# The combine stage with its keys, values and queries made ahead for all batches, in 64-row tiles, and with its row statistics on GpSimd

### Which function is being tuned?

```python
def _mha(q, k, v, Wq, bq, Wk, bk, Wv, bv, Wo, bo):      # q: tokens x, k = v: slots o
    qh = (q @ Wq + bq).reshape(Bq, Lq, H, dh)            # H = 16, dh = 8
    kh = (k @ Wk + bk).reshape(Bq, -1, H, dh)
    vh = (v @ Wv + bv).reshape(Bq, -1, H, dh)
    scores = jnp.einsum('bqhd,bkhd->bhqk', qh, kh) / jnp.asarray(np.sqrt(dh), q.dtype)
    attn = jax.nn.softmax(scores, axis=-1)
    out = jnp.einsum('bhqk,bkhd->bqhd', attn, vh).reshape(Bq, Lq, Dm)
    return out @ Wo + bo
...
out = _mha(x, o, o, c_Wq, c_bq, c_Wk, c_bk, c_Wv, c_bv, c_Wo, c_bo)
...
x = _layernorm(x + out, axis=-1)
```

### Which lines change?

Keys and values: `kb` and `vb` get 8 heads x 16 slots = 128 columns for all 16 batches, in two instructions each (batches 0 to 3, then 4 to 15), the keys by VectorE out of PSUM (their bias added by a matmul), the values by GpSimd. Rows 0 to 63 hold heads 0 to 7, rows 64 to 127 heads 8 to 15, and each matmul of scores or of values reads one half of the rows; both halves of the scores go to banks 2 and 3 of the same batch, so the scores of batch t wait for the subtraction of t-1. The queries of all batches are made in pairs in the middle stage and at its end in place of `keep_warm`, and are written over `x1T_all`. The layer norm's small operations on 128x2 elements go from VectorE to GpSimd.

```diff
+RT = 2
+HT = H // RT
+KR = P // RT
+EARLY_B = 4
...
-        ckT, cvT = (A_i.rearrange("p q c -> p (q c)")[:, k * B * S:(k + 1) * B * S].rearrange(
-            "p (b s) -> p b s", s=S) for k in range(2))
+        cvT = A_i.rearrange("p q c -> p (q c)")[:, 0:B * S].rearrange("p (b s) -> p b s", s=S)
+        kb, vb = (exp_sb.rearrange("p h f -> p (h f)")[:, k * B * HT * S:(k + 1) * B * HT * S].rearrange(
+            "p (b h s) -> p b h s", h=HT, s=S) for k in range(2))
...
-        kb = part_of([2, H, S])
-        vb = part_of([2, H, S])
...
-        cqT = part_of([2, N])
...
-        cp = part_of([2, 2, HS])
+        cp = part_of([2, RT, 2, P])
...
+        psum = ctx.enter_context(nc.psum_tensor("psum", [P, 8, 512], F32))
+        bank = [psum[:, i, :] for i in range(8)]
...
+            def queries(n):
+                wait(pe, c_q, n - 1)
+                for k in range(2):
+                    final = mm(bank[2 + n % 2][:, k * N:(k + 1) * N], slot("c_Wq"), x1T_all[:, 2 * n + k, :], start=True,
+                               stop=True)
+                final.then_inc(c_qps, 1)
             flat = "p s b -> p (s b)"
-            pe.wait_ge(d_o, 2)
             pe.wait_ge(s_res, B)
             pe.wait_ge(s_x1T, B)
+            queries(0)
+            pe.wait_ge(d_o, 2)
             mm(bank[0][:, 0:S * B], slot("d_Wo"), dOT[:, :, :].rearrange("p b s -> p s b"), start=True,
                stop=True).then_inc(e_pe, 1)
-            keep_warm(4)
+            queries(1)
             pe.wait_ge(e_chain, 1)
             mm(bank[1][:, 0:S * B], const("mean"), eo[:, :, :].rearrange(flat), start=True, stop=True).then_inc(e_pe, 1)
-            keep_warm(6)
+            queries(2)
             pe.wait_ge(e_chain, 3)
             for c in range(2):
                 final = mm(bank[1][:, c:c + 1], esq.rearrange(flat)[:, c * P:(c + 1) * P], const("mean")[:, 0:1],
                            start=True, stop=True)
             final.then_inc(e_pe, 1)
-            keep_warm(12)
+            queries(3)
+            queries(4)
             pe.wait_ge(e_chain, 5)
             pe.wait_ge(e_zero, 1)
             mm(bank[1][:, 0:S * B], ones_f[:, :], ediag.rearrange("p c n -> p (c n)"), start=True,
                stop=True).then_inc(e_pe, 1)
-            keep_warm(4)
+            queries(5)
             pe.wait_ge(e_chain, 7)
+            pe.wait_ge(c_q, 6)
             for p in range(2):
                 pe.wait_ge(l_exp[p], 16 * PAIRS)
@@ -764,43 +780,37 @@
                 down(g)
...
-            keep_warm(3)
+            mm(bank[0][:, 0:S * B], ident, slot("c_bk").to_broadcast([P, S * B]), start=True, stop=False)
+            queries(7)
             pe.wait_ge(e_chain, 9)
-            mm(bank[0][:, 0:S * B], slot("c_Wk"), eo2[:, :, :].rearrange("p s b -> p b s"), start=True, stop=True)
-            mm(bank[0][:, S * B:2 * S * B], slot("c_Wv"), eo2[:, :, :].rearrange("p s b -> p b s"), start=True,
+            mm(bank[0][:, 0:S * B], slot("c_Wk"), eo2[:, :, :].rearrange("p s b -> p b s"), start=False,
                stop=True).then_inc(e_pe, 1)
-
-            keep_warm(5)
-            pe.wait_ge(e_chain, 11)
+            mm(bank[1][:, 0:S * B], slot("c_Wv"), eo2[:, :, :].rearrange("p s b -> p b s"), start=True,
+               stop=True).then_inc(e_pe, 1)
+            pe.wait_ge(c_q, PAIRS)
             def combine(j, p, has):
                 t = 2 * j + p
                 if has(0):
-                    pe.wait_ge(c_q, t + 1)
-                    pe.wait_ge(c_kb, t + 1)
-                    wait(pe, c_sub, t - 1)
+                    if t in (0, EARLY_B):
+                        pe.wait_ge(c_kb, 1 + (t > 0))
+                    wait(pe, c_sub, t)
                     for h in range(2):
-                        final = mm(bank[2 + p][:, h * HS:(h + 1) * HS], cqT[:, p, h * P:(h + 1) * P],
-                                   kb[:, p, :, :].rearrange("p h s -> p (h s)"), start=True, stop=True)
-                    final.then_inc(c_sps, 1)
-                if has(1):
-                    queries(*later(j, p, 1), bank[0])
+                        for r in range(RT):
+                            rows = slice(r * KR, (r + 1) * KR)
+                            final = mm(bank[2 + r][:, h * P:(h + 1) * P],
+                                       x1T_all[rows, t, h * P:(h + 1) * P],
+                                       kb[rows, t, :, :].rearrange("p h s -> p (h s)"), start=True,
+                                       stop=True)
...
                             final = nc.tensor.transpose(bank[4 + p][:, c * N + h * P:c * N + (h + 1) * P],
-                                                        cp[:, p, h, c * P:(c + 1) * P], ident)
+                                                        cp[:, p, c, h, :], ident)
...
-                    pe.wait_ge(c_vb, t - 1)
+                    if t - 2 in (0, EARLY_B):
+                        pe.wait_ge(c_vb, 1 + (t > 2))
                     wait(pe, c_vo, t - 2)
-                    for c in range(2):
-                        final = mm(bank[1][:, c * D:(c + 1) * D],
-                                   vb[:, p, :, :].rearrange("p h s -> p (h s)")[:, c * P:(c + 1) * P],
-                                   slot("c_Wo"), start=True, stop=True)
-                    final.then_inc(c_vops, 1)
-            steps(pe, combine, 6, 2, 0, B + 3)
+                    for r in range(RT):
+                        rows = slice(r * KR, (r + 1) * KR)
+                        mm(bank[r][:, 0:D], vb[rows, t - 2, :, :].rearrange("p h s -> p (h s)"),
+                           slot_sb[rows, slot_at["c_Wo"]], start=True, stop=True).then_inc(c_vops, 1)
+            for t in range(B + 3):
...
+            def q_out(n):
+                act.wait_ge(c_qps, n + 1)
+                nc.scalar.activation(x1T_all[:, 2 * n:2 * n + 2, :].rearrange("p a n -> p (a n)"), bank[2 + n % 2][:, :],
+                                     ACT.Identity, bias=slot("c_bq")).then_inc(c_q, 1)
+            for n in range(6):
+                q_out(n)
...
+            for n in range(6, PAIRS):
+                q_out(n)
+            act.wait_ge(e_pe, 7)
+            nc.scalar.activation(cvT[:, :, :].rearrange("p b s -> p (b s)"), bank[1][:, 0:S * B], ACT.Identity,
+                                 bias=slot("c_bv")).then_inc(c_v, 1)
             def combine(j, p, has):
                 t = 2 * j + p
...
-                    act.wait_ge(c_vops, t - 1)
-                    nc.scalar.activation(vo[:, p, :, :].rearrange("p c d -> p (c d)"), bank[1][:, 0:2 * D],
-                                         ACT.Copy).then_inc(c_vo, 1)
+                    act.wait_ge(c_vops, RT * (t - 1))
+                    nc.scalar.activation(vo[:, p, :, :], psum[:, 0:RT, 0:D], ACT.Copy).then_inc(c_vo, 1)
...
-            mask = const("headmask").rearrange("p (h s) -> p h s", h=H)
-            pool.wait_ge(e_chain, 10)
-            def keys(j, p):
-                t = 2 * j + p
-                wait(pool, c_sps, t - 1)
-                tt(kb[:, p, :, :], ckT[:, bass.ds(t, 1), :].to_broadcast([P, H, S]), mask, ALU.mult).then_inc(c_kb, 1)
-            keys(0, 0)
-            pool.wait_ge(e_chain, 11)
+            pool.wait_ge(c_v, 1)
+            for b0, b1 in ((0, EARLY_B), (EARLY_B, B)):
+                tt(vb[:, b0:b1, :, :], cvT[:, b0:b1, :].unsqueeze(2).to_broadcast([P, b1 - b0, HT, S]),
+                   const("tilemask").unsqueeze(1).unsqueeze(3).to_broadcast([P, b1 - b0, HT, S]),
+                   ALU.mult).then_inc(c_vb, 1)
...
-                if has(1):
-                    keys(*later(j, p, 1))
...
-                    tt(vb[:, pb, :, :], cvT[:, bass.ds(2 * jb + pb, 1), :].to_broadcast([P, H, S]), mask,
-                       ALU.mult).then_inc(c_vb, 1)
                     pool.wait_ge(c_rec, t)
...
                 if has(-3):
                     _, pc = later(j, p, -3)
+                    pool.wait_ge(c_mv, t - 2)
+                    tt(cve[:, pc, :], cmv[:, pc, :, 1], eps_sb[:, :], ALU.add).then_inc(c_ve, 1)
+                    tt(cnmean[:, pc, :], cmv[:, pc, :, 0], minus_one[:, :], ALU.mult).then_inc(c_nmean, 1)
+                    wait(pool, c_y, t - 4)
                     pool.wait_ge(c_ve, t - 2)
-                    wait(pool, c_y, t - 4)
                     tt(crstd[:, pc, :], cve[:, pc, :], minus_half[:, :], ALU.pow).then_inc(c_rstd, 1)
+                    pool.wait_ge(c_nmean, t - 2)
+                    pool.wait_ge(c_rstd, t - 2)
+                    tt(cnb[:, pc, :], cnmean[:, pc, :], crstd[:, pc, :], ALU.mult).then_inc(c_nb, 1)
...
-                     ALU.add))
+            def keys(b0, b1):
+                heads = bank[0][:, b0 * S:b1 * S].rearrange("p (b s) -> p b s", s=S)
+                tt(kb[:, b0:b1, :, :], heads.unsqueeze(2).to_broadcast([P, b1 - b0, HT, S]),
+                   const("tilemask").unsqueeze(1).unsqueeze(3).to_broadcast([P, b1 - b0, HT, S]),
+                   ALU.mult).then_inc(c_kb, 1)
```

(99 more changed lines are left out.)

### What did one profiled run look like?

How to read it: one execution, slowest core, us unless ns; L and a number is a source line. 1 busy time by engine, 2 the same in 40 slices (tenths; PEclk the granted TensorE clock), 3 DMA queues, 4 the chain that set the end, 5 groups by cost and what they waited for, 6 DMA issues and landing times.

```text
span 319.2 us, 6957 instructions
## 1 busy us (share of the span) xinstructions
PE 284.7 (89%) x2033; PEld 245.6 (77%) x2033; DVE 255.0 (80%) x648; ACT 163.8 (51%) x389; POOL 181.1 (57%) x210
## 2 busy tenths in 40 slices
PE   1899899999999999999998799978898798888862
PEld 0757799999999999999997688854355687777751
DVE  2787899999989999899986657753562799999993
ACT  2221355555455555554545666760262556666644
POOL 2131788898888888988887200000102667777761
PEclk9999999999999999999999999999999999999998
DMA  7465014344333444343231036520000012112121
GB/s 240 158 170 220 0 33 150 142 127 147 109 99 127 142 148 143 120 148 120 74 119 43 10 100 196 166 84 0 2 2 0 0 50 64 60 60 65 66 86 49
DMA packets 18938, 30.64 MB, mean 96 GB/s; under 512 B 2467, under 2 KB 14886, under 8 KB 18918
## 3 DMA queue, kind: packets, MB, share of 16 engines
q1 hardware_dynamic: 18918, 30.39, 29.4%
HBM read 26.19 MB, written 4.20 MB: 95 GB/s over the span
## 4 chain that ended last, share of the span: by engine, by line
PE 68%; DVE 14%; issue 8%; POOL 5%; ACT 2%; DMA 1%; DVEq 1%; POOLq 0%; SPq 0%; ACTq 0%
PE bank L614 7%; PE bank L546 7%; PE bank L603 7%; PE bank L620 6%; PE bank L642 4%; PE bank L550 3%; PE bank L666 3%; DVE cmax L1410 2%; DVE shared L1421 2%; PE bank L734 2%; PE bank L654 2%; PE bank L591 2%; PE bank L474 2%; PE bank L592 2%; PE bank L590 2%
## 5 line engine op out<-in xcount | busy, mean ns | idle before, releaser
L1062 POOL TENSOR_TENSOR shared<-shared 128x768 f32<-128x768 f32 x16 | 29.4, 1839 | 10.6 <-DVE shared L1295 10.3
L1295 DVE TENSOR_TENSOR shared<-bank,A_i 128x384 f32<-128x384 f32 x64 | 32.6, 550 | 2.9 <-PE bank L550 2.4
L1056 POOL TENSOR_TENSOR shared<-shared 128x768 f32<-128x768 f32 x16 | 29.5, 1845 | 6.8 <-DVE shared L1254 6.5
L1295 DVE TENSOR_TENSOR shared<-bank,A_r 128x384 f32<-128x384 f32 x64 | 31.2, 551 | 0.3
L1064 POOL TENSOR_TENSOR shared<-shared 128x768 f32<-128x768 f32 x16 | 29.1, 1821 | 0.2
L614 PE MATMUL bank<-dft_i_sb,shared 128*128 128x128 f32 x192 | 25.4, 282 | 1.9 <-ACT shared L910 1.3
L603 PE MATMUL bank<-main_sb,shared 128*128 128x128 f32 x192 | 25.9, 280 | 1.1 <-POOL shared L1056 1.1
L614 PEld LDWEIGHTS bank<-dft_i_sb,shared 128*128 128x128 f32 x192 | 22.6, 191 | 3.6 <-issue 2.3
L1101 POOL TENSOR_TENSOR shared<-shared,crec 128x512 f32<-128x512 f32 x16 | 16.9, 1058 | 15.0 <-DVE crec L1439 15.0
L603 PEld LDWEIGHTS bank<-main_sb,shared 128*128 128x128 f32 x192 | 24.1, 192 | 1.7 <-POOL shared L1056 1.5
L1078 POOL TENSOR_TENSOR erstd<-eve,smalls 128x2 f32<-128x2 f32 x1 | 0.8, 799 | 42.4 <-DVE eve L1366 42.4
(11 more groups left out here) (204 smaller groups left out, 852.2 us busy)
## 6 DMA issues: line engine op xcount, KB each, us to landing
exp_sb<-experts SPq DMA_DIRECT2D x16, 768.0 KB, 4.4
xT_sb<-xT SPq DMA_DIRECT2D x16, 128.0 KB, 2.2
x_sb<-x SPq DMA_DIRECT2D x16, 128.0 KB, 2.0
x_scratch<-x_sb SPq DMA_DIRECT2D x16, 128.0 KB, 1.7
tokens_in<-x_scratch SPq DMA_DIRECT2D x16, 128.0 KB, 2.1
x_sb<-x_scratch SPq DMA_DIRECT2D x16, 128.0 KB, 2.0
out<-shared SPq DMA_DIRECT2D x16, 128.0 KB, 1.7
shared<-bias SPq DMA_DIRECT2D x4, 256.0 KB, 2.6
```

The lines of the kernel that those rows point to most:

```text
L1056: tt(g_sb[:, :, :, :].rearrange("p c h n -> p c (h n)"), y_sb[:, :, :, :].rearrange("p c h n -> p c (h n)"), u_sb[:, pb, :, :], ALU.mult). ...
L1062: tt(Y_r[:, :, :], rr[:, :, :], ii[:, :, :], ALU.subtract).then_inc(s_Y, 1)
L1295: last = tt(o[:, q, :], bank[b + q][:, 0:CH], a[:, q, :], ALU.mult)
```

### How fast was the old version?

| | |
|---|---|
| time, median of 3 | 322.18 us |
| the profiled execution: its own time, its span | 320.96 us, 319.2 us |
| busy share of the span: PE, DVE, ACT, POOL | 89%, 80%, 51%, 57% |
| busy from 252 to 316 us (64 us): PE, DVE, ACT, POOL | 52.45, 59.71, 39.96, 46.49 us |
| combine stage, per batch, PE: one query matmul's two records, from start to the next matmul | 0.44 us |
| ACT: query L975, copies L986 and L989, exponential L994, normalising L1002 | 0.47, 0.60, 0.38, 0.63, 0.87 us |
| POOL: keys L1085, values L1097, product L1101, power L1108 | 0.72, 0.73, 1.06, 0.69 us |
| granted TensorE clock over the span | 0.996 |

### Did it help?

Faster: a run takes 3.2% less time than it did.

The kernel after takes 311.48 us (median of 4 runs, 310.76 to 311.81), the kernel before, timed beside it, 322.01 us (4 runs, 320.29 to 323.48). The ratio is 0.9684 with a 95% interval of 0.9634 to 0.9734: faster by 8.6 to 11.8 us. The forecast was 311.8 us.

The account below looks back on a forecast made before the run. The prediction took VectorE to set the combine stage's pace. From 322.2 us it took 10.9 us for the steady batches and added 0.5 us at the end, with +0.6 and -0.6 us elsewhere, giving 311.8 us, range 308 to 317.

Parts of the forecast that it names:

- VectorE sets the pace, and the statistics are what burdens it: Combine stage: VectorE, busy 59.7 of 64 us, sets the pace; losing two lines takes its batch from 4.06 to 3.06 us.
- The addition stands still while GpSimd works: Combine stage: the variance addition lasts 0.98 us beside GpSimd's 1.06 us product, 0.17 us in the drain with GpSimd idle.
- GpSimd would have room, since it loses the masks: Combine stage: GpSimd loses 1.45 us of mask products, gains three operations of 0.19 to 0.26 us, and has 2.4 us a batch.
- The 64-row scores overlap and cover the loss of the second score buffer: Combine stage: overlapping halves give TensorE about 2.6 us a batch, else 3.4; VectorE's 1.4 us after the subtraction just covers scores.
- the feared loop of 4.2 us a batch: Combine stage, strongest opposing case: single score buffer and non-overlapping products expose all hand-overs, ending at 324.5 us; slower given 0.03.
- 3.25 us a batch instead of 4.06, over 13.4 steady batches: 10.9 us less: Combine stage: the steady batch falls from 4.06 to 3.25 us; 0.8 us x 13.4 batches put at 10.9 us less.
- The middle stage +0.6: Middle stage: queries are longer than the fillers they replace, and ScalarE must empty them before the experts start, +0.6 us.
- the start of the combine stage -0.6: Combine stage's start: begins some 0.6 us sooner, since VectorE makes the first keys straight from PSUM.
- the end +0.5 us: End of the kernel: the longer statistics chain on GpSimd costs +0.5 us.

### Why was the prediction right?

The main cause is VectorE's pace in the combine stage. Before, VectorE needed 4.06 us a batch without a gap, and 0.98 us of that was an addition on 128x2 elements (a tensor_scalar) that stood still until GpSimd's 1.06 us product ended. The change took it and a 0.11 us product off VectorE, and 11 steady batches took 34.57 us instead of 44.61, which is 10.0 us less. The whole kernel went from 322.01 to 311.48 us, 10.5 us less. One term of the forecast's sum was mis-sized, the 10.9 us for the combine stage, and that the total came out as forecast is partly luck; both are told below.

**VectorE sets the pace, and the statistics are what burdens it.** Confirmed. With everything else of the change kept and the layer norm's row statistics (the addition and the small product) back on VectorE, the kernel took 323.45 us, 4.11 us a batch, against 321.0 for the kernel before. Within the changed kernel, moving them was worth about 12 us.

**The addition stands still while GpSimd works.** Confirmed, by a change of order alone. In the kernel with the statistics back on VectorE, the reciprocal that releases GpSimd's product was put behind the aggregate and the addition, so that GpSimd was idle when the addition ran. The addition's row fell from a median of 1022 ns to 168 ns, and the kernel from 323.45 to 316.63 us. The Trainium skill, "SBUF — State Buffer", section "Who interferes with whom", says that VectorE and GpSimd share a pair of ports as an exclusive lock, that a tensor_scalar can take it in some of its modes, and that a tensor_reduce on this chip never does. The traces agree with what this would do, though they don't show the port itself: the tensor_scalar ended within 0.04 us of GpSimd's product in the kernel before and in the one with the statistics back, and the tensor_reduce that overlaps the same product in the kernel after takes 0.69 us as ever.

**GpSimd would have room, since it loses the masks.** Confirmed, and it is why the two halves of the change need each other. The statistics moved alone, with the masks left on GpSimd, brought 2.4 us (318.62 us against 321.0): GpSimd became the limit at 3.89 us a batch. The rest of the change alone, masks and queries made ahead and the scores in halves, cost 2.4 us, 2.2 of them between the first and the fifth maximum, where the granted clock fell to 0.50. Together they brought 10.5 us.

**The 64-row scores overlap and cover the loss of the second score buffer.** Confirmed in the steady state, so the feared loop of 4.2 us a batch did not come. Each batch's scores, now in 64-row halves, took 0.61 to 0.72 us against 1.03 to 1.13 us before, and from the sixth maximum on, at full clock, the waits show none of VectorE for them. Three gaps of about 0.3 us before a maximum are put down to issue, and came after the scores were done (at 271.63 us, for a maximum at 272.30). TensorE was busy 2.9 us a batch where 2.6 was forecast, which cost nothing there.

**3.25 us a batch instead of 4.06, over 13.4 steady batches: 10.9 us less.** This is the step that missed, and it hides two errors that partly cancel. (0.8 us x 13.4 gives 10.7 us; the 10.9 comes from the unrounded 0.81. No row gives the 13.4: from the first to the sixteenth maximum there are 15 intervals.) The steady batch was better, 3.14 us on average, so 11 of them gave 10.0 us. The first four intervals were not steady ones: before they took 11.45 us, after 13.97, a loss of 2.5 us that the sum had no term for. The net of the two is 7.5 us and not 10.9. The loss came with the clock: TensorE stood idle from 245.0 to 247.2 us, since VectorE spent 2.35 us on the keys of all batches before it took the first maximum and, with the subtraction, freed the only score buffer, and the granted clock was 0.50 from 246 to about 259.5 us. With filler matmuls behind the first scores it stayed at 1.00, the four intervals took 10.75 us, less than before the change, and the kernel 309.59 us. In the kernel before, whose first scores came with fillers and queries around them, the clock had held at 1.00.

**The middle stage +0.6, the start of the combine stage -0.6, the end +0.5 us.** Measured +0.73, -0.74 and -0.35 us. The last was wrong in sign. From the last aggregate to the normalising it did grow, 1.2 to 1.5 us, but the drain as a whole got shorter.

By marks in the two traces the changed parts add to -7.9 us, and the forecast had -10.4 for them, 2.5 us more. That it still met 311.48 us within 0.3 us is partly luck, and two things without a link to the change made up for the 2.5 us. 1.3 us lie in unchanged code ahead of the changed parts, where the six traces scatter by 3 us. Another 1.4 us lie between the executions: the profiled one of the kernel before was 1.05 us faster than its median, and that of the kernel after 0.33 us slower. The medians differ by 10.5 us, with an interval of 8.6 to 11.8.

What stays open: three of the 11 steady batches are 3.4 us long instead of 3.05. Their gaps stand before the 9th, 11th and 13th maximum, which is each time that VectorE's program goes back to the start of its loop over two batches, and nowhere else in the steady batches; whether the jump is their cause was not tried. Nor was a second score buffer at the start, or the later batches' keys behind the first maximum, or the new place of the reciprocal in the kernel before with nothing else changed.

### What carries over to other kernels?

When a tiny instruction on VectorE has a row as long as the GpSimd instruction beside it and ends with it, suspect that it is waiting and not working, as it was here: look for the same line at a moment when GpSimd is idle (0.17 us here), and then move it to another engine or ahead of what releases GpSimd. Add up the work of the engine that is to take it before moving it: here the statistics alone were worth 2.4 us, because GpSimd was full, and the rest of the change alone cost 2.4 us. When fillers are taken out, or a long instruction is put in front of a pipeline's first steps, look at the granted clock there.

### What did the runs show that was not expected?

TensorE stood idle for 2.2 us at the start of the combine stage, from 245.0 to 247.2 us, and the granted clock was at 1.2 GHz from about 246 to 259.5 us, some 13.5 us. From 247 to 258 us TensorE was busy 8.62 of the 11 us. At that clock a batch's eight score records took 1.22 us instead of 0.61 to 0.72.
